# Expert units placed inside the attention steps, and row scatters in whole runs, in a one-core attention and mixture-of-experts kernel

## The chip, the cores and the metric

The kernel runs on one core of one Trainium2 chip. A core has five engines that work side by side and wait for each other by semaphores: TensorE (PE in the rows; its weight loads are PEld), VectorE (DVE), ScalarE (ACT), GpSimd (POOL) and SyncE (SP). Data moves between HBM and the on-chip memory by DMA. Here SP issues the plain transfers and POOL issues the indirect ones (scatters). The metric is the device time of one execution in microseconds (us), as the median of several runs.

## The reference, cut to what matters

`x` has 8 batches of 1024 tokens with 128 channels.

```python
# attention, 16 heads of 8 channels, phi(x) = elu(x) + 1
qkv = (x @ W_qkv + b_qkv).reshape(b, s, 3, H, D)
pq, pk = (_phi(q), _phi(k))
kv = jnp.einsum('bshd,bshm->bhmd', pk, v)
z = 1.0 / (jnp.einsum('bshd,bhd->bsh', pq, pk.sum(axis=1)) + 1e-06)
attn = jnp.einsum('bshd,bhmd,bsh->bshm', pq, kv, z)
...
# feed-forward part: router, top 2 of 8 experts, and a shared expert
logits = xn @ gate_w.T
tk_probs, tk_idx = jax.lax.top_k(probs, TOP_K)
out = _swiglu(xf, sWg, sWu, sWd)
```

To `out` each token's two experts add their own `_swiglu` (inner width 256) with the token's weights. A residual sum and a layer norm stand around the attention and around the feed-forward part.

## The kernel before, in words

**Steps.** The program first runs eight attention steps, one for each batch (`step(s)`, a function of that name on each engine). Step s makes keys and values (`keys_values`, L687/L688), the sums over keys (L693) and the attention (`attn`, L641) of batch s. In between it runs the shared expert (`shared`, L705 for gate and up, L728 for down) and the router (transposes of u L740, `logits` L747, `ranks` L757 to L760) of batch s-1, and the transposes and queries of batch s+1 (L661, L676). VectorE works through a list with numbered positions, `main`; other generators (`phi`, `x_stats`, `weights`, `router`, `slots`, `products`) take turns at positions that tables such as `ROUTER_AT` give. Each engine runs its own instructions strictly in order.

**Rows and units.** When a batch is routed (`slots` on VectorE, semaphore `slots_ready`), POOL scatters its rows to their experts' regions in HBM (`scatter`, L597, 16 indirect DMAs for a batch, 8 tiles by 2 experts). An expert unit is 256 rows of one expert: SP loads the rows (`load_unit`, L444) and the gate and up weights (`load_weights`, L439). PE transposes the rows (L836) and makes gate and up (`gate_up`, L847) and, two units later, down (`down`, L857). ACT copies the transposed rows (L1041), takes the silu of the gate (L947) and scales the result y (L1055). DVE multiplies silu and up (the "hidden", L1236). POOL scatters y to the tokens' places (`scatter_y`, L607, 2 indirect DMAs a unit).

**Order before.** 72 units run behind the eight steps. The first 32 (`N1`) go by one table that is made from the first five batches. They run with the routing of batches 6 and 7 between them, and the shared expert of these two batches (`late_stages`) stands after unit 7 and after unit 31 with no unit beside it. The last 40 units go by a second table; their first rows wait until all rows of all eight batches have landed and the pads are written. Units alternate between two gate banks (`bank_g`) and two up banks (`bank_p`). From unit 53 (`C_FROM`) DVE also runs the final layer norm, 3 pieces a unit, and part of the norm's scaling runs on ACT from units 62 and 67 (`C_NORM_FROM`). The rest of the norm and the stores follow the last unit.

**POOL before.** For batches 0 to 4 a scatter issues four and then waits for all four. From batch 5 on, each waits for the one two before it (`WINDOW`). The row scatters of batches 6 and 7 stand between the y scatters of units (`SCATTER_AFTER`), so the y of the units behind them wait in the same queue.

## Time and profile before

| | us |
|---|---|
| median of 3 runs | 512.54 (508.98 to 515.64) |
| span of the profiled execution | 584.1 |
| PE busy | 451.5 (77%) |
| DVE busy | 330.8 (57%) |
| ACT busy | 273.5 (47%) |
| POOL busy | 273.7 (47%) |

The profiled execution is longer than the runs without a profile. Its time is told by the chain of waits: the chain of work that ended last, followed back step by step. A row of the chain gives a start, a length and what the time was spent on.

### The profile page before, as it was taken

The page shows a single profiled execution, that of the slowest core. Times are in us where ns is not written, and L with a number is a line of the kernel's source. Part 1 is how long each engine was busy: PE and PEld are TensorE (multiplying, and loading weights), DVE is VectorE, ACT ScalarE, POOL GpSimd, SP SyncE. Part 2 cuts the span into 40 slices and gives each one's busy share as a digit, 9 for nine tenths or more (in the row PEclk, how much of TensorE's full clock was granted, in tenths as well). Part 3 has the DMA queues.
Part 4 walks back from the last instruction along what each step waited for, and adds up shares of the span by engine and source line. Part 5 has one row for each costly group of instructions (what it writes and reads, how often), then busy time and mean ns, then how long its engine had stood idle before and what let it go on. Part 6 is the DMA issues. An engine that isn't in the chain of part 4 may idle for free.

```text
span 584.1 us, 9487 instructions
## 1 busy us (share of the span) xinstructions
PE 451.5 (77%) x2583; PEld 359.8 (62%) x2592; DVE 330.8 (57%) x1408; ACT 273.5 (47%) x633; POOL 273.7 (47%) x328
## 2 busy tenths in 40 slices
PE   5877997888888887798856999613899988898710
PEld 5545665656566565586645989511598877797610
DVE  7696968787877779255611258200232221995587
ACT  4535564655555555146314465200353444246573
POOL 4000055554545454555664555676035665566650
PEclk9997999999999999799997899955999989799955
DMA  7950011111101110565153555441155557885636
GB/s 253 312 205 2 0 43 40 37 42 36 42 31 47 36 42 33 173 173 157 58 148 102 150 162 162 146 128 64 40 154 157 161 153 226 305 303 152 238 111 239
DMA packets 41910, 73.92 MB, mean 127 GB/s; under 512 B 8835, under 2 KB 23814, under 8 KB 40838
## 3 DMA queue, kind: packets, MB, share of 16 engines
q1 hardware_dynamic: 33158, 54.48, 30.8%
q0 software_dynamic: 8704, 18.89, 8.9%
q8 instruction: 19, 0.31, 0.2%
q14 instruction: 29, 0.24, 0.1%
HBM read 45.82 MB, written 27.53 MB: 126 GB/s over the span
## 4 chain that ended last, share of the span: by engine, by line
PE 44%; DVE 16%; another core or an unknown queue 13%; issue 8%; DMA 7%; ACT 6%; SPq 5%; POOL 1%; POOLq 0%; DVEq 0%; ACTq 0%
PE bank_g L847 8%; PE bank_p L847 7%; PE bank_h L857 6%; PE bank_p L641 3%; PE bank_t L747 3%; PE bank_g L705 3%; PE bank_h L705 3%; PE bank_t L836 3%; DVE st_r L1156 3%; DVE keep L1270 2%; PE bank_g L728 2%; DMA keep<-in_L_attn_x 2%; PE bank_p L688 2%; DMA slots_dram<-keep 2%
## 5 line engine op out<-in xcount | busy, mean ns | idle before, releaser
L597 POOL DMA_INDIRECT slots_dram<-u_rows,slot_i x128 | 124.2, 970 | 170.2 <-DVE u_rows L1408 92.4
L857 PE MATMUL bank_h<-wdn,hid_s 128*128 x576 | 80.1, 284 | 10.1 <-ACT att L1055 4.8
L857 PEld LDWEIGHTS bank_h<-wdn,hid_s 128*128 128x128 f32 x576 | 78.8, 200 | 14.0 <-issue 10.0
L847 PE MATMUL bank_g<-xbT,wgu_slots 128*128 128x256 f32 x288 | 77.9, 395 | 6.7 <-DMA wgu_slots<-wgu_dram 5.3
L847 PE MATMUL bank_p<-xbT,wgu_slots 128*128 128x256 f32 x288 | 77.8, 394 | 3.0 <-issue 2.1
L1236 DVE TENSOR_TENSOR hid_s<-act_s,bank_p 128x512 f32<-128x512 f32 x36 | 24.7, 686 | 84.4 <-ACT act_s L947 48.5
L847 PEld LDWEIGHTS bank_p<-xbT,wgu_slots 128*128 128x128 f32 x288 | 56.8, 199 | 12.7 <-issue 2.9
L607 POOL DMA_INDIRECT routed_dram<-pk,yi x40 | 38.9, 973 | 51.9 <-ACT pk L1055 42.5
L847 PEld LDWEIGHTS bank_g<-xbT,wgu_slots 128*128 128x128 f32 x288 | 51.1, 198 | 12.3 <-issue 5.9
L607 POOL DMA_INDIRECT routed_dram<-pqT,yi x40 | 42.3, 1056 | 24.7 <-ACT pqT L1055 14.6
L1236 DVE TENSOR_TENSOR hid_s<-q_e,bank_p 128x512 f32<-128x512 f32 x36 | 24.6, 683 | 40.4 <-ACT q_e L947 18.7
L607 POOL DMA_INDIRECT routed_dram<-att,yi x32 | 30.7, 960 | 19.8 <-ACT att L1055 11.3
L947 ACT ACTIVATE act_s<-bank_g 128x512 f32<-128x512 f32 x36 | 21.7, 602 | 38.0 <-PE bank_g L847 18.8
L607 POOL DMA_INDIRECT routed_dram<-wgu_slots,yi x32 | 31.6, 986 | 16.9 <-ACT wgu_slots L1055 9.9
L1041 ACT ACTIVATE xbT<-bank_t 128x256 f32<-128x256 f32 x72 | 27.8, 389 | 20.1 <-PE bank_t L836 9.4
L688 PE MATMUL bank_p<-wqkv,xnT 128*128 128x256 f32 x128 | 35.9, 380 | 0.0
L1247 DVE TENSOR_TENSOR hid_s<-act_s,bank_h 128x512 f32<-128x512 f32 x16 | 10.8, 680 | 37.4 <-remote 32.7
L1156 DVE BATCH_NORM_STATS2 st_r<-keep 128x6 f32<-128x128 f32 x128 | 30.2, 281 | 2.3 <-DMA keep<-in_L_attn_x 1.8
L705 PE MATMUL bank_g<-uT,swgu 128*128 128x512 f32 x56 | 30.7, 631 | 1.0 <-issue 1.0
L705 PE MATMUL bank_h<-uT,swgu 128*128 128x512 f32 x56 | 28.4, 610 | 0.0
L1055 ACT ACTIVATE att<-bank_h,yw 128x128 f32<-128x128 f32 x32 | 10.1, 370 | 37.2 <-remote 32.4
L947 ACT ACTIVATE q_e<-bank_g 128x512 f32<-128x512 f32 x36 | 21.8, 606 | 12.0 <-PE bank_g L847 5.8
(285 smaller groups left out, 918.7 us busy)
## 6 DMA issues: line engine op xcount, KB each, us to landing
wgu_slots<-wgu_dram SPq DMA_DIRECT2D x72, 256.0 KB
xn<-slots_dram SPq DMA_DIRECT2D x36, 144.0 KB
v<-slots_dram SPq DMA_DIRECT2D x36, 144.0 KB
keep<-in_L_attn_x SPq DMA_DIRECT2D x8, 512.0 KB, 3.9
pair_rows<-routed_dram SPq DMA_DIRECT2D x4, 1024.0 KB
out_dram<-keep SPq DMA_DIRECT2D x7, 512.0 KB
wgu_dram<-keep SPq DMA_DIRECT2D x2, 1024.0 KB, 5.3
slots_dram<-u_rows,slot_i POOLq DMA_INDIRECT x128
```

Of the source, the lines that this page charges most:

```text
L597: g.indirect_dma_start(slots_dram, bass.IndirectOffsetOnAxis(ap=slot_i[par][:, c * NT + t:c * NT + t + 1], axis=0), u_row[par][:, t, :], N ...
L607: g.indirect_dma_start(routed_dram, bass.IndirectOffsetOnAxis(ap=yi[:, h % (2 * YB), at:at + 1], axis=0), yb[h % YB][:, at, :], None).then ...
L641: mm(bank_p[i % 2][:, 256 * h:256 * h + E + HEADS], pqT[:, t * P:(t + 1) * P], kvm[:, :], start=h == 0, stop=False)
L688: last = mm(o, xnT[:, t * P:(t + 1) * P], wqkv[:, E:3 * E], start=False, stop=True)
L705: last = mm(bank[:, :], swgu[:, which * INTER + c * P:which * INTER + (c + 1) * P], uT_at(m)[:, half * 512:(half + 1) * 512], start=True, ...
L747: last = mm(bank_t[1][:, t * NE:(t + 1) * NE], uT_at(k)[:, t * P:(t + 1) * P], gate_c[:, :], start=True, stop=True)
L847: last = mm(bank[i % 2][:, c * W:(c + 1) * W], w_unit(i)[:, which * INTER + c * P:which * INTER + (c + 1) * P], xbT[:, i % XDEEP, :], star ...
L857: last = mm(bank[:, t * E:(t + 1) * E], hid[:, i % XDEEP, c * W + t * P:c * W + (t + 1) * P], wdn[:, ds(e, 1), c * E:(c + 1) * E].rearrang ...
L947: A(act_g[n % XDEEP], bank_g[n % 2][:, :], ACT.Silu).then_inc(silu, 1)
L1041: A(xbT[:, n % XDEEP, :], x_bank(n)[:, 0:W], ACT.Copy).then_inc(xbT_sb, 1)
L1156: k = inc(v.bn_stats(st(t), src(t)))
L1236: v.tensor_tensor(hid[:, n % XDEEP, :], act_g[n % XDEEP], bank_p[n % 2][:, :], ALU.mult).then_inc(hid_sb, 1)
```

## The change

Steps 0 to 3 stay, except that a small table of units is made on DVE in step 3. Steps 4 to 8 become mixed (`mixed(s)`; step 8 has no attention of its own, only the shared expert and the router of batch 7). Each mixed step has 12 slots: 8 expert units and 4 pieces of the shared expert, in the order `ORDER` (`L_ORDER` in step 8). The units of step s come from batches that were routed two steps earlier or more; six small tables replace the one first table, and a last table (24 places) holds the rest. There are 71 units: 40 in mixed steps, 8 behind them, then 23. All mixed units use one gate bank and one up bank, one bank for the transposed rows and one for y. POOL issues the 16 row scatters of batch s-2 at the front of step s in one run, each waiting for the one four before it, and then the y of units, three units behind. SP loads the next step's rows in the middle of a step, behind a wait for the row scatters. The final norm starts at unit 61 and its early scaling at unit 68. Buffers are laid out anew so that attention and units can be alive at the same time. Cut to its core:

```diff
-XDEEP = 4
...
+RING = 4
...
+ORDER = ("e", "e", "e", "s", "s", "e", "e", "s", "s", "e", "e", "e")
+L_ORDER = ("e", "e", "e", "e", "s", "s", "s", "s", "e", "e", "e", "e")
...
-C_LOAD_AT = (51, 53, 55, 57, 59)
-C_FROM = 53
+C_LOAD_AT = (60, 61, 62, 63, 64)
+C_FROM = 61
 C_STRAND = 3
-C_NORM_FROM = {0: 62, 1: 67}
+C_NORM_FROM = {0: 68}
...
+M_HIDDEN_AT = (26, 33, 38, 48, 53, 58, 62, 66, 70, 76, 80, 86)
...
+        def gate_bank(k):
+
+            return gate_banks[k % 2 if k >= PLAIN else 0]
...
+                for half in range(2):
+                    if j < LISTS and i == (ROWS_AT if j < LISTS - 1 else LAST_ROWS_AT)[half]:
...
+                        rows_landed(min(j + 3, B))
+                        for at in range(half * HALF, half * HALF + HALF):
+                            load_unit((j + 1) * QU + at)
...
+            def scatter(k, i):
+                if i == 0:
+                    pool.wait_ge(slots_ready, k + 1)
...
+                if at >= LANES:
+                    pool.wait_ge(lane_out[i % LANES], 16 * (at // LANES))
...
-            for k in range(SEVENTH):
-                scatter(k, k % 2)
-            for n in range(SCATTER_AFTER[0]):
-                scatter_y(n)
-            scatter(SEVENTH, SEVENTH % 2)
...
+            for s in range(MIX, PLAIN_STEP + 1):
+                for n in range((s - MIX) * QU, (s - MIX) * QU + QU):
+                    every = Y_EVERY if s < PLAIN_STEP else Y_EVERY_LAST
+                    for i in range(n % QU * every, min(n % QU * every + every, 2 * NT)):
+                        scatter(s - 2, i)
+                    if n >= Y_BEHIND:
+                        scatter_y(n - Y_BEHIND)
...
+            def gate_up(k, n):
+
+                pe.wait_ge(w_in[n % WSLOTS], 16 * (n // WSLOTS) + 16)
+                pe.wait_ge(xbT_sb, n + 1)
+                f = MIX + k // PER_STEP
+                for bank, which, ready, read in ((gate_bank(k), 0, gate_ps, silu), (up_bank(k), 1, up_ps, hid_sb)):
+                    if k % PER_STEP == 0 and f < B:
+                        pe.wait_ge(pk_sb, 4 * f + which + 1)
+                    elif k:
+                        pe.wait_ge(read, k if k <= PLAIN else k - 1)
...
+            def mixed(s):
...
+                for i, (k, n, piece) in enumerate(slots):
+                    if has(s) and i == SUMS_SLOT:
+                        sums(s)
...
+                    if piece is None:
+                        if n + MIX_AHEAD < first + QU:
+                            transpose_x(n + MIX_AHEAD)
+                        gate_up(k, n)
+                    else:
+                        shared_gate_up(k, m, *piece)
...
+                    if DOWN_AFTER <= i < PER_STEP - 1:
+                        down_of(i - DOWN_AFTER)
```

**POOL, all its scatters.** Before, from the first row scatter to the y of unit 19 (the buffers `pk`, `pqT`, `wgu_slots` and `att` are the four places of y):

```order
L597 DMA slots_dram<-u_rows,slot_i 69632x144 x96
L607 DMA routed_dram<-pk,yi 24576x128 x8
L597 DMA slots_dram<-u_rows,slot_i 69632x144 x16
L607 DMA routed_dram<-pqT,yi 24576x128 x8
L607 DMA routed_dram<-wgu_slots,yi 24576x128 x8
L607 DMA routed_dram<-att,yi 24576x128 x8
L607 DMA routed_dram<-pk,yi 24576x128 x8
L597 DMA slots_dram<-u_rows,slot_i 69632x144 x16
```

With the change, all of them (`pair_rows` is here the buffer of all four places of y):

```order
L655 DMA slots_dram<-u_rows,slot_i 69632x144 x48
L665 DMA routed_dram<-pair_rows,yi 24576x128 x10
L655 DMA slots_dram<-u_rows,slot_i 69632x144 x16
L665 DMA routed_dram<-pair_rows,yi 24576x128 x16
L655 DMA slots_dram<-u_rows,slot_i 69632x144 x16
L665 DMA routed_dram<-pair_rows,yi 24576x128 x16
L655 DMA slots_dram<-u_rows,slot_i 69632x144 x16
L665 DMA routed_dram<-pair_rows,yi 24576x128 x16
L655 DMA slots_dram<-u_rows,slot_i 69632x144 x16
L665 DMA routed_dram<-pair_rows,yi 24576x128 x16
L655 DMA slots_dram<-u_rows,slot_i 69632x144 x16
L665 DMA routed_dram<-pair_rows,yi 24576x128 x68
```

The y of the first 37 units move in among the row scatters, 5 to 8 units at a time, and the last 68 scatters, those of units 37 to 70, stand behind the rows of batch 7.

**PE, the middle of a step, at the logits.** Before, in step 3, from the second half of u's transposes to the first ranks (`uT` and `swgu` are the shared expert's input and weights):

```order
L740 MATMUL bank_t0<-ident,u_rows 128x128 x4
L747 MATMUL bank_t1<-gate_c,uT 128x8 x8
L705 MATMUL bank_g1<-uT,swgu 128x512
L705 MATMUL bank_h1<-uT,swgu 128x512
L705 MATMUL bank_h0<-uT,swgu 128x512
L705 MATMUL bank_g1<-uT,swgu 128x512
L728 MATMUL bank_g0<-swdn,hid_s 128x128 x8
L757 MATMUL bank_t1<-oh_bf,tri 128x64
```

With the change, in step 4, from the logits on (`wdn` and `wgu_slots` are an expert's weights, `xb1` its rows):

```order
L892 MATMUL bank_g0<-uT,swgu 128x512
L892 MATMUL bank_h0<-uT,swgu 128x512
L909 REGISTER_ALU x2
L909 ISA
L909 MATMUL bank_h1<-wdn,hid_s 128x128
L909 ISA
L909 MATMUL bank_h1<-wdn,hid_s 128x128 x3
L870 MATMUL bank_g1<-ident,xb1 128x128 x2
L884 MATMUL bank_g0<-xbT,wgu_slots 128x256 x2
L884 MATMUL bank_h0<-xbT,wgu_slots 128x256 x2
L870 MATMUL bank_g1<-ident,xb1 128x128 x2
L884 MATMUL bank_g0<-xbT,wgu_slots 128x256 x2
```

The pieces of the shared expert moved from four banks to the pair `bank_g0` and `bank_h0`, which the units between them use as well, and downs and transposes of units now stand between a gate and the next gate.

**DVE, the attention's division in a mixed step.** Before, in step 6, the four pairs of tiles follow each other (`zr` is the reciprocal), and the shared expert's hidden stands behind them:

```order
L1255 RECIPROCAL zr<-bank_p 128x32
L1259 TENSOR_TENSOR att<-bank_p,zr 128x128 x2
L1255 RECIPROCAL zr<-bank_p 128x32
L1259 TENSOR_TENSOR att<-bank_p,zr 128x128 x2
L1247 TENSOR_TENSOR hid_s<-act_s,bank_h 128x512
L1156 BN_STATS st_a<-att 128x6 x3
```

With the change, in step 5, from the second pair on (`unit_pack`, `own_terms`, `own_f`, `before_i` and `own_i` belong to the table of units):

```order
L1389 RECIPROCAL zr<-bank_p 128x32
L1605 TENSOR_REDUCE own_f<-own_terms 128x1
L1607 SCALAR_TENSOR_TENSOR before_i<-unit_e 128x1
L1393 TENSOR_TENSOR work<-bank_p,zr 128x128 x2
L1610 CAST own_i<-own_f 128x1
L1611 TENSOR_SCALAR before_i<-before_i 128x1
L1389 RECIPROCAL zr<-bank_p 128x32
L1614 TENSOR_TENSOR unit_pack<-own_i,before_i 128x1
L1393 TENSOR_TENSOR work<-bank_p,zr 128x128 x2
L1370 TENSOR_TENSOR hid_s<-act_s,bank_h 128x512
L1389 RECIPROCAL zr<-bank_p 128x32
L1393 TENSOR_TENSOR work<-bank_p,zr 128x128 x2
```

A unit's hidden (`hid_s`) has its fixed place between the third and the fourth pair of the division, and the table's small instructions stand among them.

## Rows read from the trace of the kernel before

**Rows 1.** The core's span and its mean granted clock.

```profile
core 0: 584.1 us, clock 0.913
```

**Rows 2.** The chain of waits, its shares of the span.

```profile
by line: another core or an unknown queue 12.5%; issue 7.7%; PE bank_g L847 7.5%; PE bank_p L847 6.6%; PE bank_h L857 5.9%; PE bank_p L641 2.9%; PE bank_t L747 2.9%; PE bank_g L705 2.7%; PE bank_h L705 2.6%; PE bank_t L836 2.5%; DVE st_r L1
```

**Rows 3.** The chain's long pieces by time: start, length, what it was.

```profile
...
248.02 1.71 PE bank_g L847 x4
...
259.84 2.53 another core or an unknown queue
...
274.63 1.10 PE bank_g L705 x2
...
287.79 0.86 PE bank_g L847 x4
...
377.91 32.52 another core or an unknown queue
...
421.56 0.87 PE bank_g L847 x4
...
447.44 3.89 another core or an unknown queue
...
475.62 2.56 DMA wgu_slots<-wgu_dram
478.29 1.88 PE bank_g L847 x4
...
550.09 3.84 another core or an unknown queue
...
562.79 2.26 DMA routed_dram<-pqT,yi
```

**Rows 4.** PE by time in step 4: start, length; in brackets the idle before.

```profile
131.81 0.28 PE L687 MATMUL bank_p<-bias_bf,ones_bf 128*128 128x256 bf16 x1 [0.61 <-DVE pqT L1217]
...
140.15 0.66 PE L740 MATMUL bank_t<-ident,u_rows 128*128 128x128 f32 x4 [1.43 <-issue]
...
148.09 1.88 PE L705 MATMUL bank_h<-uT,swgu 128*128 128x512 f32 x4
149.80 1.02 PE L705 MATMUL bank_g<-uT,swgu 128*128 128x512 f32 x2
150.97 2.05 PE L728 MATMUL bank_g<-swdn,hid_s 128*128 128x128 f32 x16
154.05 0.20 PE L757 MATMUL bank_t<-oh_bf,tri 128*128 128x64 bf16 x1 [1.03 <-issue]
```

**Rows 5.** One attention step: busy time of each engine, clock, DMA share.

```profile
127.20:158.00 30.80, 26.70 (x156) 18.61 (x157) 24.25 (x124) 17.71 (x37) 15.55 (x17) 1.00 0.12 40
```

**Rows 6.** PE by time, two neighbouring units among the last 40.

```profile
436.65 1.03 PE L847 MATMUL bank_g<-xbT,wgu_slots 128*128 128x256 f32 x4
...
439.49 1.03 PE L847 MATMUL bank_g<-xbT,wgu_slots 128*128 128x256 f32 x4
```

**Rows 7.** DVE by time: the last unit's hidden, a table's small instruction.

```profile
550.43 0.69 DVE L1236 TENSOR_TENSOR hid_s<-q_e,bank_p 128x512 f32<-128x512 f32 x1 [1.39 <-PE bank_p L847]
...
561.66 0.17 DVE L1168 TENSOR_TENSOR mean_r<-st_r 128x16 f32<-128x16 f32 x1
```

**Rows 8.** POOL by time: batch 7's rows, then y in one run.

```profile
351.00 0.96 POOL L597 DMA_INDIRECT slots_dram<-u_rows,slot_i  x1 [1.55 <-DVE u_rows L1408]
...
376.30 0.96 POOL L607 DMA_INDIRECT routed_dram<-pqT,yi  x1 [0.30 <-issue]
...
405.39 0.96 POOL L607 DMA_INDIRECT routed_dram<-att,yi  x1 [0.30 <-issue]
```

**Rows 9.** SP's queue by time: issue of four units' rows.

```profile
409.68 3.47 SPq L444 DMA_DIRECT2D v<-slots_dram  x4
```

**Rows 10.** ACT by time: the last y, then the norm's scaling.

```profile
557.13 0.63 ACT L1055 ACTIVATE pqT<-bank_h,yw 128x128 f32<-128x128 f32 x2 [1.27 <-PE bank_h L857]
557.64 8.56 ACT L1065 ACTIVATE keep<-keep,shift,r_c 128x128 f32<-128x128 f32 x22
```

More of the change, by code:

```diff
@@ new lines, in slots_of, with own_ring @@
+        def slots_of(step):
+            j, shared, unit = step - MIX, 0, (step - MIX) * QU
+            for i, what in enumerate(order(j) if step < PLAIN_STEP else ("e",) * QU):
+                k = j * PER_STEP + i
+                if what == "e":
+                    yield k, unit, None
+                    unit += 1
+                else:
+                    yield k, None, (shared // 2, shared % 2)
+                    shared += 1
+        def own_ring(m):
+            return 0 <= m < MIX - 1
@@ new lines, in gate_up @@
+            def gate_up(k, n):
[7 more added lines that the diff above has]
+                        pe.wait_ge(read, k if k <= PLAIN else k - 1)
+                    for c in range(IC):
+                        last = mm(bank[:, c * W:(c + 1) * W], w_unit(n)[:, which * INTER + c * P:which * INTER + (c + 1) * P], xbT[:, n % RING, :], start=True, stop=True)
+                    last.then_inc(ready, 1)
@@ new lines, in shared_gate_up, with y_bank_read @@
+            def shared_gate_up(k, m, half, c):
+                pe.wait_ge(uT_sb, 2 * m + half + 1)
+                for bank, which, ready, read in ((gate_bank(k), 0, gate_ps, silu), (up_bank(k), 1, up_ps, hid_sb)):
+                    pe.wait_ge(read, k)
+                    mm(bank[:, :], swgu[:, which * INTER + c * P:which * INTER + (c + 1) * P], uT[:, half * 512:(half + 1) * 512], start=True, stop=True).then_inc(ready, 1)
+            read_of = {}
+            def y_bank_read(bank, done, count):
+                if bank.name in read_of:
+                    pe.wait_ge(*read_of[bank.name])
+                read_of[bank.name] = done, count
@@ new lines, in _ @@
+            for n in range(PLAIN_UNIT, N1):
+                plain(LISTS - 1, n, e)
+            load_pack(LISTS)
+            for i in range(X_AHEAD):
+                transpose_x(N1 + i)
+            for n in range(N1, UNITS):
+                if n % QU == 0:
+                    e = group_experts()
+                plain(n // QU, n, e)
+                if n % QU == PACK_AT and n // QU + 1 < GROUPS:
+                    load_pack(n // QU + 1)
+            for n in range(UNITS - DOWN_AFTER, UNITS):
+                down(n, e[n % QU])
@@ L1575, in closing @@
-            def closing(m, tail):
-                yield from slots(m, m % 2)
-                for _ in tail:
-                    yield
-                dv.wait_ge(slots_ready, B)
-                v.tensor_copy(total_bf[:, :], total[:, :]).then_inc(oh_ready, 1)
-                yield
-            def second_last(m):
-                yield from slots(m, m % 2)
-                yield from weights(m, m % 2)
-            def some(strand, count):
-                for _ in range(count):
-                    next(strand)
-                    yield
+                yield from numbers(N1, TABLE)
```

992 lines of the change are left out of this document (527 added, 465 removed).

## The prediction

> **What bounds the kernel now.** I read first the span and clock, then the chain of waits with its shares and its pieces in order of time, then PE, DVE, POOL, SP and ACT by time at the places that the change touches.
>
> The profiled execution spans 584.1 us [rows 1], 71.6 more than the median of 512.54. The chain explains the difference: 12.5% of it, 73.0 us, is "another core or an unknown queue" [rows 2], time in which an engine waits and the profile shows no work that releases it. 584.1 - 73.0 = 511.1, so the runs without a profile behave as if these waits were hardly there. I make the sum against this quiet time of 511.1 and read the result as a difference to the median (1.4 us lies between them).
>
> Behind the start-up, the quiet chain has three parts. The middle runs from the start of step 4 at 131.8 [rows 4] to the first of the last 40 units at 421.6 [rows 3]: 289.8 us, of which six unknown pieces (2.53 is the first and 32.52 the last of them [rows 3]) are 53.2, so 236.6. It holds four steps, two shared experts that stand alone, and 32 units. The end runs from 421.6 to 584.1: 162.5, less five unknown pieces (3.89 the first, 3.84 the last [rows 3], 16.9 in all) 145.6. It holds 40 units and a tail of 33.7 behind the start of the last hidden at 550.4 [rows 7]. What lies ahead is 131.8 less about 3 of the 73.0 that are left, 128.9.
>
> In a step PE is the busiest engine, but not full: 26.70 of 30.8 us [rows 5], and this counts overlapping ends. Four shared matmuls last 1.88 by their rows while the next one starts after 1.71 [rows 4], so the busy time stands for 24.3 (26.70 x 1.71 / 1.88) to 26.7 of work. I take 25.5, which leaves 5.3 idle in each step; three of its pieces are 0.61 behind DVE, 1.43 and 1.03 of issue [rows 4]. The units run at PE's pace: one starts 2.84 behind the other [rows 6].
>
> **The change part by part.**
>
> *The start.* The small table in step 3 adds some 25 to 40 dependent instructions to DVE's list, each 0.17 long [rows 7]. DVE is busy for 24.25 of 30.8 [rows 5]. Bounds: nothing (all in DVE's idle time) and 6 (all on the path); I take 2.5, since they sit among positions at which DVE waits for others. 128.9 + 2.5 = 131.4.
>
> *Mixed steps 4 to 7.* Work on PE: 25.5 + 8 x 2.84 = 48.2. If units fill none of the idle time, a step is 30.8 + 22.7 = 53.5. Most of the idle pieces get a cover: between the sums over keys and the attention now stands a slot of matmuls (1.43 goes), and the ranks stand five slots behind the logits (1.03 goes). What stays is the head of a step, where keys and values need the queries' exponentials from ACT, the sums need the last keys from DVE and the first up bank needs the keys read out of it. I leave 1.8 of the 5.3, so 50.0 for a step; step 4 has no two downs ahead of it and takes 49. Steps 4 to 7: 49 + 150 = 199.
>
> The other engines in 50 us: DVE 24.25 + 8 x 0.69 [rows 5, 7] + some 42 small table instructions at 0.17 (7.1) + 8 small ones for the units' indices, about 38. POOL: in one run a scatter comes 1.27 behind the other (29.09 us over 23 distances from 376.30 to 405.39 [rows 8]), so 16 + 16 need 40.5. Both fit, DVE with the smaller reserve, because its order is fixed.
>
> *Step 8.* The shared expert alone took 13.2 with its waits (274.63 to 287.79 [rows 3]); its work is about 11. With 22.7 for units, 3 for transposes, logits and ranks and 2 of waits: 38.5. The middle with 40 units is then 199 + 38.5 = 237.5, against 236.6 for 32 units before.
>
> *Eight plain units:* 22.7.
>
> *Rows of batch 7.* The next 23 units wait for them. They are routed near the end of DVE's list of step 8, and POOL must first place the y of unit 36; I put the first row scatter at the end of step 8. 16 x 1.27 = 20.3, then 2.26 for a landing [rows 3], 3.5 for SP to issue four units' rows [rows 9] and 2.56 for weights whose issue is queued behind them on SP [rows 3]: 28.6, against 22.7 of plain units, so PE waits 5.9, and the first unit behind an idle PE is slower by 1 to 2 (a gate of 1.88 follows a wait where others take 0.87 [rows 3]). I take 7. From below: 1, if the rows are routed 5 us earlier. From above: 12, since the 16 rows of batch 7 before needed 25.3 (351.00 to 376.30 [rows 8]) with two in flight and could with four too.
>
> *23 units:* 65.3. The pair loads for the final norm stand on SP ahead of weights and wait for the y of 56 units, as they did before (a PE wait for weights of 2.56 stands there [rows 3]): 4, between 0 and 8.
>
> *The tail.* The norm's work on DVE starts with unit 61 instead of 53, over 10 units instead of 19, and on ACT one group instead of two is scaled early. Behind the last y, ACT already scales 22 tiles in 8.56, 0.39 each [rows 10]; the 16 tiles that fall behind it cost up to 6.2. DVE's share lies beside them. From 0 to 6.2 I take 3.8: 37.5.
>
> Sum: 131.4 + 237.5 + 22.7 + 7 + 65.3 + 4 + 37.5 = 505.4, against 511.1. That is 5.7 less; from the median of 512.5 it gives **507**. The gain is one unit fewer (2.8) and the idle of four steps and two lone shared experts that units fill, some 14 in all; the wait for batch 7 and the longer tail give two thirds of it back.
>
> **A rule against the change.** The 40 mixed units have one gate and one up bank. A gate in the next slot waits for the silu of this one, an up for the hidden (0.69 [rows 7]) of this one. Before, two banks alternate, and units follow at 2.84 with nothing idle [rows 6]; no run here shows one bank. The Trainium skill, "Perfetto Trace Analysis", section "Matmuls", says that independent matmul groups should rotate through different PSUM banks, so that emptying one lies beside the next group's matmuls. By it each of the 12 slots would show some of the hidden's time, up to 8 us in a step, and the sum would go towards 540. I don't take it, since a down and a transpose stand between an up and the next up along with the next gate: 2.84 less 0.87 leaves 1.97 for a hidden of 0.69.
>
> **The rivals.**
>
> *A, the steps at PE's pace (faster).* Waits of a step go to nothing (48.2, four times 1.8 less) and the rows of batch 7 come with a wait of 1 to 3. That is 7 + 4 to 6 less, **495**. For it: no engine but PE has over 41 of 50 us. Against it: three hand-overs at a step's head go PE, ACT, DVE, PE one after the other.
>
> *B, the single banks bind (slower).* DVE's hidden has a fixed place between the attention's division, the table and the router, each of which waits for PE or ACT. If it comes late, the next up waits, and with it all that PE has behind it. If a half of the slots lose one hidden (0.69), a step loses 4.1 more; if all do, 8.3. For four steps and step 8 that is 20 to 40: **527** at the low end. It decides (2% over the median, 522.8) from 15.8 us on, 3.2 in a step or 0.26 in a slot. For it: DVE is busy for about 38 of 50, in order. Against it: the reserve of 1.97 less 0.69.
>
> *C, the unknown waits count (faster).* They stand where POOL places scatter behind scatter; the longest, 32.5, lies in the run of 24 from 376.30 to 405.39 [rows 3, 8]. If the runs without a profile hold some 10 us of them, and the change ends this run by ordering POOL anew, the time falls to about **495** without A. Against it: the quiet time meets the median without them.
>
> *D, POOL bounds the end.* From the first row of batch 7 it needs 20.3 + 68 x 1.27 = 106.7, and 21.3 follow a last scatter (562.79 to 584.1 [rows 1, 3]): 128. PE's way from there is 22.7 + 7 + 65.3 + 4 + 37.5 = 136.5. It would bind from 1.37 for a scatter on, and at the 1.58 of batch 7's rows before it would add 18: **525**.
>
> **How the numbers follow.** My case (500 to 516) has 0.45, A 0.28, B 0.17, C 0.05, D 0.05. About 2% is what a measurement of this kernel can tell from no change: under 502.3 is faster, over 522.8 slower. A and C and the low edge of my case give 0.37 faster; B and most of D with a little of my case 0.20 slower; 0.43 stays within. The range leaves out the ends of A and B: 490 to 526; that of my case alone is 500 to 516.
>
> **What would show it.** In the profile after: from one step's keys and values to the next 50 us (48 for A, over 53 for B), with PE's idle at the head and not in front of each up. For B, idle before the up matmuls that ends by DVE's hidden. For the rows of batch 7: one PE wait of about 7 ahead of the last 23 units, with slower matmuls behind it. POOL's 16 rows about 20 long. The last hidden 37 ahead of the end. The unknown waits may again lengthen the profiled span, and then only what is left of it counts. I am wrong if the steps differ from 50 by over 3, or if a wait stands where I see none: weights or rows for a step's units that come late from SP, whose queue waits for row scatters in the middle of each step.

## The result and the profile after

The changed kernel takes 516.82 us (median of 4 executions, 515.86 to 519.66) against 512.02 (508.98 to 515.64) of the kernel before on the same chip: a ratio of 1.0122, interval 1.0063 to 1.0181. It is slower by 1.2% by this ratio, and by 4.8 us between the medians. The forecast was 507, a gain of 1%: the time lies in the range, and the direction is wrong.

The profiled execution spans 517.9 us (the kernel before [rows 1]: 584.1). It is the longest of the four, 519.66 us as a run and so 2.8 above the median, and this is part of the differences in the table below. Its chain of waits has no entry for another core or an unknown queue any more (before: 12.5% [rows 2]). The shares of the span by engine in that chain:

```profile
PE 50%; DVE 24%; POOL 8%; DMA 6%; issue 6%; ACT 4%; SPq 1%; DVEq 0%; POOLq 0%
```

Busy time by stretch of the changed kernel answers to [rows 5]. Columns: stretch and its length, busy us (and instructions) of PE, PE's weight loads, DVE, ACT and POOL, granted clock, DMA share, GB/s. The first three are steps 4 to 6, then step 8, the eight plain units, the wait for the rows of batch 7, and the last 23 units up to the last hidden:

```profile
129.92:179.48 49.56, 47.81 (x293) 38.80 (x294) 30.47 (x159) 26.27 (x61) 24.97 (x26) 1.00 0.40 117
179.48:229.49 50.01, 48.74 (x302) 39.61 (x301) 32.86 (x168) 28.83 (x69) 30.81 (x32) 1.00 0.37 111
229.49:279.72 50.23, 48.81 (x302) 39.61 (x301) 31.84 (x162) 28.83 (x69) 30.66 (x32) 1.00 0.37 111
...
329.51:374.17 44.66, 39.35 (x224) 30.65 (x223) 23.79 (x122) 22.32 (x48) 31.55 (x33) 0.96 0.37 114
374.17:396.15 21.98, 21.34 (x130) 19.11 (x128) 13.17 (x49) 11.05 (x28) 16.50 (x19) 1.00 0.61 189
396.15:403.49 7.34, 2.52 (x10) 1.08 (x9) 0.59 (x4) 2.16 (x6) 5.75 (x6) 0.69 0.67 189
403.49:479.69 76.20, 70.58 (x414) 64.19 (x414) 37.12 (x110) 36.04 (x96) 54.54 (x56) 0.94 0.73 236
```

Against the terms of the forecast's sum:

| term | forecast | after | difference |
|---|---|---|---|
| start of step 4 | 131.4 | 129.92 | -1.5 |
| steps 4 to 7 (129.92 to 329.51) | 199 | 199.6 | +0.6 |
| step 8 | 38.5 | 44.66 | +6.2 |
| eight plain units | 22.7 | 21.98 | -0.7 |
| wait for batch 7's rows | 7 | 7.34 | +0.3 |
| 23 units and the pair loads | 69.3 | 76.2 | +6.9 |
| behind the last hidden | 37.5 | 38.2 | +0.7 |
| sum | 505.4 | 517.9 | +12.5 |

The steps came out as forecast, with PE busy for 48.7 of 50.0 us by its rows, which count overlapping ends; two terms near the end did not. What happens in the last one stands on DVE and PE by time (start, length; in brackets the idle before and what ended it). DVE:

```profile
445.24 0.69 DVE L1370 TENSOR_TENSOR hid_s<-act_s,bank_p 128x512 f32<-128x512 f32 x1 [2.15 <-PE bank_p L884]
453.12 1.22 DVE L1828 TENSOR_TENSOR work<-work 128x1024 f32<-128x1024 f32 x1 [7.19 <-DMA work<-routed_dram]
...
456.04 0.67 DVE L1370 TENSOR_TENSOR hid_s<-work,bank_h 128x512 f32<-128x512 f32 x1
```

PE:

```profile
456.76 1.93 PE L884 MATMUL bank_h<-xbT,wgu_slots 128*128 128x256 f32 x4 [3.98 <-DVE hid_s L1370]
...
480.79 1.62 PE L909 MATMUL bank_h<-wdn,hid_s 128*128 x6 [2.49 <-DVE hid_s L1370]
```

L1828 is the final norm's first sum. It waits 7.19 us for the load of the first pair, and as DVE works in order, the hidden of the next unit (456.04) stands behind it; PE then waits 3.98 and later 2.49 for hiddens. From 453.12 on, DVE has next to no reserve left:

```profile
453.12:515.38 62.26, 23.33 (x130) 20.92 (x130) 58.94 (x191) 31.85 (x84) 21.82 (x21) 0.70 0.58 219
```

58.94 of 62.26 us are busy, with the norm and the last hiddens. So the end follows the norm's first sum by 517.9 - 453.12 = 64.8 us, and a PE that is earlier does not shorten this (experiment 4). What holds that sum is its load. On SP's queue, and then in the chain, where nothing but SP's queue lies between PE's up of unit 60 and the load:

```profile
443.04 0.33 SPq L498 DMA_DIRECT2D wgu_slots<-wgu_dram  x1
444.15 0.33 SPq L503 DMA_DIRECT2D xb<-slots_dram  x1
444.79 0.33 SPq L516 DMA_DIRECT2D work<-routed_dram  x1
```

```profile
441.43 0.88 PE bank_h L884 x4
...
444.79 8.31 DMA work<-routed_dram
```

The load has two conditions. It needs the y of unit 55, which POOL places, and in SP's program it stands at unit 60 (`C_LOAD_AT`), behind SP's wait for PE's up of that unit. POOL by time shows batch 7's rows, then y with no pause:

```profile
373.41 0.96 POOL L655 DMA_INDIRECT slots_dram<-u_rows,slot_i  x1 [0.64 <-DVE u_rows L1542]
...
392.36 0.96 POOL L655 DMA_INDIRECT slots_dram<-u_rows,slot_i  x1 [0.30 <-issue]
393.62 0.96 POOL L665 DMA_INDIRECT routed_dram<-pair_rows,yi  x1 [0.30 <-issue]
...
440.36 0.96 POOL L665 DMA_INDIRECT routed_dram<-pair_rows,yi  x1 [0.30 <-issue]
```

The sixteen rows start 1.26 us apart (18.95 over 15 distances). The y of unit 55 is issued at 440.36; by the 2.16 to 4.27 us that such a y took to land in the runs below, it is there between 442.5 and 444.6. SP issues weights behind the up of unit 60 at 443.04, a unit's rows at 444.15, and the load at 444.79 with no wait between. So in this execution PE's way to unit 60 holds the load, and POOL is ready up to 2 us ahead of it.

The theory that the experiments set out with gave the load to POOL. It is called P, L, or, for its last link, N: **POOL's scatters (batch 7's rows, then y) hold the start of the pair load, and the load and some 64 us of DVE's norm give the end.** As the chain shows, its first half is not what this execution does; experiment 1 tests how far it is from it. Its rivals, called Q and R in the expectations, put the loss elsewhere: PE's way (step 8, the waits of the last units) sets the end, or the later norm costs nothing and the mixing itself does. What came out of them is the last link of P, with PE's way and POOL's close together ahead of it.

### The profile page after: what moved, and what is told of

Same layout as the page of the kernel before. It is cut to its first block, busy times and chain, and to the rows that moved or that the text cites. A ratio compares the mean times of both kernels' runs of the same rounds, so it can differ in the third digit from the quotient of the medians.

```text
span 517.9 us, 9625 instructions
## 1 busy us (share of the span) xinstructions
PE 435.0 (84%) x2578; PEld 350.5 (68%) x2578; DVE 339.9 (66%) x1560; ACT 273.6 (53%) x629; POOL 267.1 (52%) x325
## 4 chain that ended last, share of the span: by engine, by line
PE 50%; DVE 24%; POOL 8%; DMA 6%; issue 6%; ACT 4%; SPq 1%; DVEq 0%; POOLq 0%
POOL slots_dram L655 7%; PE bank_h L909 6%; PE bank_g L884 6%; PE bank_h L884 6%; PE bank_g L892 3%; PE bank_h L892 3%; DMA slots_dram<-u_rows,slot_i 3%; PE bank_h L919 3%; PE bank_t L813 2%; DVE keep L1404 2%; PE bank_p L701 2%; PE bank_p L884 2%; DVE hid_s L1370 2%; PE bank_p L754 2%; DVE keep L1886 2%
## 5 line engine op out<-in xcount | busy, mean ns | idle before, releaser
L665 POOL DMA_INDIRECT routed_dram<-pair_rows,yi x142 | 138.0, 972 | 53.5 <-issue 37.2
L1370 DVE TENSOR_TENSOR hid_s<-act_s,bank_h 128x512 f32<-128x512 f32 x68 | 46.5, 683 | 85.5 <-PE bank_h L884 57.5
L884 PE MATMUL bank_h<-xbT,wgu_slots 128*128 128x256 f32 x224 | 60.1, 392 | 9.2 <-DVE hid_s L1370 9.2
L1139 ACT ACTIVATE pair_rows<-bank_h,yw 128x128 f32<-128x128 f32 x102 | 31.9, 364 | 67.0 <-PE bank_h L909 66.7
L909 PE MATMUL bank_h<-wdn,hid_s 128*128 x408 | 57.5, 287 | 4.1 <-DVE hid_s L1370 2.5
L884 PEld LDWEIGHTS bank_h<-xbT,wgu_slots 128*128 128x128 f32 x224 | 42.7, 194 | 18.3 <-DVE hid_s L1370 12.7
L884 PE MATMUL bank_p<-xbT,wgu_slots 128*128 128x256 f32 x120 | 28.4, 379 | 0.0
L754 PE MATMUL bank_p<-wqkv,work 128*128 128x256 f32 x96 | 28.3, 395 | 0.0
L1064 ACT ACTIVATE xn<-keep,nb_r,r_r 128x128 f32<-128x128 f32 x60 | 26.0, 484 | 0.6 <-DVE nb_r L1441 0.6
L884 PEld LDWEIGHTS bank_p<-xbT,wgu_slots 128*128 128x128 f32 x120 | 21.7, 191 | 2.3
```

The costliest lines, as they stand in the source:

```text
L665: g.indirect_dma_start(routed_dram, bass.IndirectOffsetOnAxis(ap=yi[:, h % (2 * YB), at:at + 1], axis=0), yb[h % YB][:, at, :], None).then ...
L754: last = mm(o, xnT[:, t * P:(t + 1) * P], wqkv[:, E:3 * E], start=False, stop=True)
L884: last = mm(bank[:, c * W:(c + 1) * W], w_unit(n)[:, which * INTER + c * P:which * INTER + (c + 1) * P], xbT[:, n % RING, :], start=True, ...
L909: last = mm(y_bank(n)[:, t * E:(t + 1) * E], hid[:, k % RING, c * W + t * P:c * W + (t + 1) * P], wdn[:, ds(e, 1), c * E:(c + 1) * E].rear ...
L1064: ins = A(xn[:, t, 0:E], kept(f, t * E, (t + 1) * E), ACT.Identity, bias=nb_r[par][:, NT + t:NT + t + 1], scale=r_r[par][:, 2 * NT + t:2 * ...
L1139: A(yb[h % YB][:, at, :], y_bank(n)[:, t * E:(t + 1) * E], ACT.Copy, scale=yw[:, h % (2 * YB), at:at + 1]).then_inc(y_sb, 1)
```

## The experiments

They ran in three groups (e, f and g); each ratio is to the kernel before on the same chip (medians 510.24, 510.75 and 509.29). The changed kernel's own ratio is 1.0122 (1.0063 to 1.0181). Executions of one kernel differ by 2 to 4 us to either side, and the profiled one can be any of them, so differences of under 0.5% between two variants are not told apart, and two profiles are compared by what waits for what rather than by their spans.

**1. POOL later, in the changed kernel.** 24 chained memsets stand on POOL behind batch 7's rows (the line that makes their semaphore is left out here and in 2).

```diff
+                    if s == PLAIN_STEP and n % QU == 0:
+                        for a in range(24):
+                            g.memset(tri[:, :], 1.0).then_inc(slow, 1)
+                            pool.wait_ge(slow, a + 1)
```

> The changed kernel, with 24 memsets of a finished constant (0.2 us each and a wait behind each, some 5 to 8 us in all) on POOL between batch 7's sixteen row scatters and the y of unit 37. Rows land as before, only y comes later. Theory P: from batch 7's rows on POOL sets the end, since it places without a pause from 373.4 to 456 us and the first pair load of the final norm waits for the y of unit 55; then the time grows by what the memsets take, 5 to 8 us, to 522 to 525. Theory Q: PE's own waits (step 8 at 44.7 us where 38.5 was forecast, and the hidden that waits behind the norm) made the miss, and POOL's delay is slack: then the time stays at 517 within 1.

Measured: 522.44 us, 1.0214 (1.0169 to 1.026). POOL by time, then DVE:

```profile
395.86 6.24 POOL L678 MEMSET tri<- 128x128 bf16 x24
```

```profile
457.40 1.22 DVE L1833 TENSOR_TENSOR work<-work 128x1024 f32<-128x1024 f32 x1 [9.13 <-DMA work<-routed_dram]
```

6.24 us on POOL, at a place on which no rows and no unit depend, move the ratio from 1.0122 to 1.0214, 4.7 us of 510. The end is again 63.9 behind the norm's first sum. The load is issued at 452.17, and in the chain it now stands behind the landing of unit 55's y:

```profile
449.35 2.63 DMA routed_dram<-pair_rows,yi
...
452.17 5.20 DMA work<-routed_dram
```

So a later y moves the end, and Q's claim that POOL's delay is slack falls. But the delay had some slack to use up: SP issues the unit's rows at 446.48, 2.3 later than in the changed kernel, so the load would have gone out 2.3 later by PE's way and goes out 7.4 later. POOL's part is 5.1; its y, relative to PE, is 6.7 later. The 1.6 between them is what POOL has in reserve in the changed kernel, where PE's way holds the load.

**2. The same in the kernel before.**

```diff
             scatter(B - 1, (B - 1) % 2)
+            for a in range(24):
+                g.memset(tri[:, :], 1.0).then_inc(slow, 1)
+                pool.wait_ge(slow, a + 1)
```

> The kernel before, with the same 24 memsets on POOL behind batch 7's row scatters. Theory P says that the change made POOL the bound of the end, and that it was not before: the time of before stays within 1 to 2 us of 512. If POOL sets the end of the kernel before as well, it grows by 5 to 8 us.

Measured: 515.94 us, 1.0103 (1.0056 to 1.0151); I expected no change. DVE by time:

```profile
431.96 1.25 DVE L1679 TENSOR_TENSOR pair_rows<-pair_rows 128x1024 f32<-128x1024 f32 x1 [11.15 <-DMA pair_rows<-routed_dram]
```

The norm's first sum waits 11.15 us for its load here too. In this kernel the load stands at unit 51 and needs the y of unit 47. That y (424.37 in the chain, 2.22 to its landing) comes right ahead of the load at 426.67, and SP, which issued the rows before it at 416.17, has waited for it. So POOL holds the load here. That it does so without the memsets as well is an estimate: SP's wait of some 10 us is longer than the 6.24 that were put in. Behind the sum things differ from the changed kernel. The end is 514.3 - 431.96 = 82.3 us behind it, since the norm starts at unit 53 and lies among more units; DVE is busy for 65.94 of the 80.04 us to 512.00, and the chain goes on through later pair loads, and from 456.87 to 481 through PE's units. My forecast of no change had left POOL's y out of the chain.

**3. The later norm alone, in the kernel before.** The pair loads, the norm and its early scaling get the changed kernel's places, and the first two stores are no longer early; nothing else is changed. The load still needs only the y of unit 47.

```diff
-STORED_FIRST = 2
+STORED_FIRST = 0
-C_LOAD_AT = (51, 53, 55, 57, 59)
-C_FROM = 53
+C_LOAD_AT = (60, 61, 62, 63, 64)
+C_FROM = 61
-C_NORM_FROM = {0: 62, 1: 67}
+C_NORM_FROM = {0: 68}
```

> The kernel before, with the final norm of the changed one: its pair loads from unit 60, its work on DVE from unit 61 (before 51 and 53), its early scaling on ACT of one group from unit 68, no early stores. Theory N: what the mixed steps gain is given back because the norm's DVE work starts 8 units later and the end then hangs on DVE; this alone then makes the kernel before slower by 5 to 9 us, to 516 to 520. Rival R: DVE's norm work had room in either place, and the loss is in the routing of batch 7 and the wait for its rows; then the kernel before stays within 2 us of 510.

Measured: 514.72 us, 1.0075 (1.0046 to 1.0104), that is +4.0: short of N's 516, and not the nothing of R. This small part of the change costs most of what the whole of it costs. Its profile (span 515.0) has no unknown waits and is the better picture of the kernel before its norm. DVE and SP by time, and two pieces of the chain:

```profile
450.81 1.23 DVE L1675 TENSOR_TENSOR pair_rows<-pair_rows 128x1024 f32<-128x1024 f32 x1 [5.00 <-DMA pair_rows<-routed_dram]
```

```profile
444.67 0.33 SPq L457 DMA_DIRECT2D pair_rows<-routed_dram  x1
```

```profile
441.31 0.88 PE bank_p L847 x4
...
444.67 6.12 DMA pair_rows<-routed_dram
```

The end lies 64.2 us behind the sum, as in the changed kernel (64.8), and the load is issued at the same time, 444.67 against 444.79, behind PE's up of unit 60 in both. POOL has no part in it here: the y of unit 47 was issued at 416.79. ACT's scaling, which I had priced, does not end it either: its last two groups wait 5.09 and 5.61 us for DVE. And PE by time: the unit with 22 more behind it starts here

```profile
409.06 1.03 PE L847 MATMUL bank_g<-xbT,wgu_slots 128*128 128x256 f32 x4
```

and in the changed kernel, after the wait for batch 7's rows, here

```profile
397.71 0.44 PE L870 MATMUL bank_g<-ident,wgu_slots 128*128 128x128 f32 x2 [1.55 <-DMA wgu_slots<-slots_dram]
...
403.49 2.07 PE L884 MATMUL bank_g<-xbT,wgu_slots 128*128 128x256 f32 x4 [1.23 <-DMA wgu_slots<-wgu_dram]
```

So with 23 units to go in both the mixing has PE 5.6 us ahead. Two things use this up before the load. The first unit behind the wait takes 5.69 us to the next gate (409.18) instead of 2.84, which leaves 2.7. And the load stands at unit 60 in both, with 10 more units behind it in the changed kernel and 11 here, which is one unit of 2.84: the ups of unit 60 are at 441.43 and 441.31. The last hiddens, which stand behind the norm on DVE, start at the same time too (479.4 without the mixing, 479.69 with it).

**4. The norm two units later, in the changed kernel.** This takes the wait for the load off DVE's way and gives PE its hiddens.

```diff
-C_FROM = 61
+C_FROM = 63
-C_NORM_FROM = {0: 68}
+C_NORM_FROM = {0: 70}
```

> The changed kernel with the norm's DVE work from unit 63 instead of 61 (its early scaling from unit 70), so that the hiddens of units 62 and 63 no longer stand behind DVE's wait for the first pair load (7.2 us). Theory N: the end hangs on the landing of the pair load (453 us) and DVE's work behind it, which stays; the time stays at 517 within 2. Theory Q (PE's wait of 4.0 us there and the low clock behind it are lost time): 511 to 513.

Measured: 517.53 us, 1.0126 (1.0082 to 1.017), no difference. DVE by time:

```profile
453.41 1.23 DVE L1828 TENSOR_TENSOR work<-work 128x1024 f32<-128x1024 f32 x1 [1.20 <-DMA work<-routed_dram]
```

The load's wait is down from 7.19 to 1.20, and the last hidden starts at 474.80 instead of 479.69, 4.9 us earlier. The end is where it was, because the norm's first sum is (453.41 against 453.12), and DVE is busy for 57.85 of the 60.09 us behind it. What PE loses behind the load (3.98 and 2.49 us of waits, most of the larger miss in the table) decided nothing.

**5. Less in front of the rows and of y(55).** Four variants of the changed kernel try to get the load issued earlier. The first moves the large table in step 8 to later positions, out of the way of batch 7's routing:

```diff
-L_TABLE_AT = tuple(range(2, 44))
+L_TABLE_AT = tuple(range(28, 70))
```

> The changed kernel, with the small table of step 8 at positions 28 to 69 of DVE's list instead of 2 to 43, so that the u rows of batch 7 (ready at 343.4 us), on which PE waits at the low clock, come some 4 us earlier. Theory Q (PE's waits in step 8 count): step 8 is 4 us shorter and so is the whole, 513. Theory P: batch 7's row scatters start only when POOL has placed the y of unit 36 at 372.8, which does not move, so PE gains in step 8 and loses the same ahead of the last 23 units: 516 to 517.

515.95 us, 1.0108 (1.0074 to 1.0142): no gain that can be told, the rows start at 375.66 (373.41 before the edit). The second has this too, and batch 6's weights and exponentials moved up into step 7:

```diff
-                    if has(m) and not has(s) and i == L_EXP_SLOT:
+                    if s == B - 1 and i == 9 or has(m) and not has(s) and i == L_EXP_SLOT:
                         router_exp(m)
...
-                if has(m) and has(s):
+                if has(m) and s < B - 1:
                     router_exp(m)
...
-                        (weights(s - 2, par), M_WEIGHTS_AT),
+                        (weights(s - 2, par) if early else nothing(), M_WEIGHTS_AT),
...
-                        (nothing() if early else weights(s - 1, 1 - par), L_WEIGHTS_AT)]
+                        (nothing() if s < B - 1 else weights(s - 1, 1 - par), (79, 80, 81, 82, 84) if early else L_WEIGHTS_AT)]
```

> As the run with the later table, and the router's exponential and the weights of batch 6 inside step 7 instead of at the front of step 8, so that POOL starts batch 6's rows some 6 us earlier (it was idle for 6.1 us ahead of them). Theory P: with both POOL and the routing of batch 7 earlier, batch 7's rows start about 4 to 5 us earlier, and the end moves with them: 512. Theory Q: no more than the run with the later table gives, since two more loads of ACT's tables stand in step 7: 513 to 515.

518.22 us, 1.0145 (1.0101 to 1.0188): missed. POOL by time shows why the rows did not come earlier:

```profile
370.36 0.96 POOL L665 DMA_INDIRECT routed_dram<-pair_rows,yi  x1 [3.82 <-ACT pair_rows L1139]
371.63 0.96 POOL L665 DMA_INDIRECT routed_dram<-pair_rows,yi  x1 [0.31 <-issue]
373.22 0.96 POOL L655 DMA_INDIRECT slots_dram<-u_rows,slot_i  x1 [0.64 <-DVE u_rows L1542]
```

POOL waits 3.82 us for a y that stands ahead of the rows. The third leaves the table where it was, routes batch 7 earlier, and puts this y behind the rows:

```diff
-L_WEIGHTS_AT = (63, 64, 65, 67, 68)
+L_WEIGHTS_AT = (56, 57, 58, 59, 60)
...
-                    if n >= Y_BEHIND:
-                        scatter_y(n - Y_BEHIND)
+                    if n >= Y_BEHIND and n not in (PLAIN_UNIT - 2, PLAIN_UNIT - 1):
+                        for y in (n - Y_BEHIND,) if n != PLAIN_UNIT else (n - 5, n - 4, n - 3):
+                            scatter_y(y)
```

> The changed kernel with the weights of batch 7 at positions 56 to 60 of DVE's list of step 8 instead of 63 to 68, and the y of units 35 and 36 behind batch 7's row scatters on POOL instead of ahead of them: the rows start at about 369 instead of 373.4 us, without any change on PE. Theory N with POOL ahead of it: rows, y of unit 55, pair load and the norm all come 4 us earlier, 513. Theory Q: PE's wait for the rows shrinks by 4 us, but the wait at the norm takes it again only in part: also about 513 to 515. If POOL and the rows are off the path: 517.

516.69 us, 1.0127 (1.0095 to 1.0159): none either. Its profiled execution, the shortest of the six, spans 512.9 and has the sum at 449.01 (512.9 - 449.01 = 63.9). My expectation had forgotten that the y's that are put behind the rows still stand ahead of y(55): POOL's work up to that point is the same. The fourth takes the third together with the edit to step 7 of the second (the lines shown for both, without the second's table):

```diff
-L_WEIGHTS_AT = (63, 64, 65, 67, 68)
+L_WEIGHTS_AT = (56, 57, 58, 59, 60)
...
+                    if s == B - 1 and i == 9 or has(m) and not has(s) and i == L_EXP_SLOT:
```

> The changed kernel with both ways to bring batch 7's rows forward: batch 6's weights in step 7 (POOL starts batch 6's rows earlier) and batch 7's weights at positions 56 to 60, with the y of units 35 and 36 behind batch 7's rows. Theory L: the first sum of the norm on DVE starts at 446 to 449 us instead of 453 and the end comes 64 us behind it, 510 to 513 in the profile. If the end does not hang on it: 517.

518.02 us, 1.0173 (1.0134 to 1.0212). POOL by time:

```profile
368.56 0.95 POOL L655 DMA_INDIRECT slots_dram<-u_rows,slot_i  x1 [8.30 <-DVE u_rows L1543]
```

The rows start 4.8 us earlier than in the changed kernel, but at the price of 8.30 us of idle time on POOL ahead of them, and the load is issued at 444.20, where it was. The span of the profiled execution, 513.8, is close above the 510 to 513 that I expected, but it is the shortest of its six, and the median shows no gain. In the four variants the load goes out at 447.13, 444.03, 443.99 and 444.20, against 444.79: none of these orders moves it by a microsecond to the better. In the first the chain comes to the load from PE's up of unit 60 again. In the other three it comes from the landing of unit 55's y, which POOL issues at 440.24, 439.53 and 440.95 (440.36 before the edits), while SP is earlier than it was (the unit's rows at 443.39, 441.82 and 442.33, against 444.15). So where PE's way was shortened by up to 2.3 us, POOL took over the load, since none of the variants takes work from POOL ahead of y(55).

**6. The rows not in a run.** The row scatters of batches 2 to 6 go between the y of units, two ahead of each unit's y; batch 7's stay in one run.

```diff
-Y_EVERY = 16
+Y_EVERY = 2
```

> The changed kernel with the sixteen row scatters of a batch spread over a step in steps 4 to 8, two ahead of each unit's y, instead of in one run at the front (batch 7's still in one run). The rows then land some 40 us behind a step's front instead of 22, while SP wants to load the next step's rows in the middle of it and has the next weights queued behind. If the run at the front is what lets the steps go at 50 us, a step grows by 5 to 10 us and the whole by 20 to 40, to 537 to 557; if rows have slack, the time stays at 517.

Measured: 523.74 us, 1.0264 (1.0218 to 1.0311), about 7 us more than with the run, and less than I expected. PE by time:

```profile
408.95 2.07 PE L884 MATMUL bank_g<-xbT,wgu_slots 128*128 128x256 f32 x4 [0.78 <-DMA wgu_slots<-wgu_dram]
```

The first of the last 23 units starts at 408.95 instead of 403.49, the pair load at 450.54 instead of 444.79, both later by 5.5 to 5.8. The runs at the front of the steps are worth their place.

**7. The row scatters alone, in the kernel before.** Here each scatter waits only for the fourth before it, as in the changed kernel, instead of for a whole group of four (batches 0 to 4) or the second before it (batches 5 to 7).

```diff
-                    if (i % LANES if k < FIRST else i) == 0 and at:
-                        for lane in lane_out:
-                            pool.wait_ge(lane, 16 * (at // LANES))
-                    if k >= FIRST and i >= WINDOW:
-                        pool.wait_ge(lane_out[(at - WINDOW) % LANES], 16 * ((at - WINDOW) // LANES + 1))
+                    if at >= LANES:
+                        pool.wait_ge(lane_out[i % LANES], 16 * (at // LANES))
```

> The kernel before with the change's row scatters alone: each scatter waits for the one four before it on its lane, instead of four and a wait for all four (batches 0 to 4) or two in flight (batches 5 to 7). Sixteen rows then take 20.3 instead of some 25 us. Theory L: in both kernels the end hangs on POOL, through the landing of the first pair load on which the norm's DVE work waits; POOL places nearly without a pause from batch 5's rows on, so 10 to 15 us less there bring the pair load 5 us earlier (then PE's pace of the units bounds it) and the time to 505 to 507. Rival: PE bounds the kernel before, and the time stays at 510 within 2.

Measured: 506.99 us, 0.9952 (0.9926 to 0.9977). DVE by time:

```profile
422.73 1.22 DVE L1672 TENSOR_TENSOR pair_rows<-pair_rows 128x1024 f32<-128x1024 f32 x1 [1.28 <-DMA pair_rows<-routed_dram]
```

DVE's wait for the load is down to 1.28, SP issues the load at 417.44 straight behind a unit's rows (416.80), and the kernel is 0.5% faster than before, within the 505 to 507 that I expected of the theory. With the norm one unit earlier on top of it:

```diff
-C_LOAD_AT = (51, 53, 55, 57, 59)
-C_FROM = 53
+C_LOAD_AT = (49, 51, 53, 55, 57)
+C_FROM = 52
-C_NORM_FROM = {0: 62, 1: 67}
+C_NORM_FROM = {0: 60, 1: 65}
```

> As the run with the change's row scatters in the kernel before, and the pair loads from unit 49 and the norm on DVE from unit 52 (51 and 53 before; the early scaling on ACT from units 60 and 65 instead of 62 and 67). Theory L: with POOL ahead, the pair load can be issued earlier, and the end moves with it by 1 to 3 us below the run without it: 503 to 506. Rival: no change against it.

Measured: 505.65 us, 0.9905 (0.9871 to 0.994), with the sum at 420.28, 2.45 earlier. Against the run without it the medians differ by 1.3 us and the intervals overlap. It is faster than both kernels: one part of the change is good by itself, and it is good at the link that P names, POOL's y ahead of the pair load.

**8. The single banks (rival B).** All units of the changed kernel, the plain and the last ones too, use one gate and one up bank.

```diff
-            return gate_banks[k % 2 if k >= PLAIN else 0]
+            return gate_banks[0]
...
-            return up_banks[k % 2 if k >= PLAIN else 0]
+            return up_banks[0]
...
-                        pe.wait_ge(read, k if k <= PLAIN else k - 1)
+                        pe.wait_ge(read, k)
```

> The changed kernel with one gate bank and one up bank for the last 31 units too, where two alternate. By the trace a down, a transpose and the next gate stand between an up and the next up (1.98 us) against some 0.9 for a hidden with its hand-over, so the units keep their 2.84 us and the time stays at 517 within 1. By the rule that independent groups of matmuls want different banks, each unit would show some of the silu's or the hidden's time, 0.3 to 0.7 us: 23 units beside the norm and 8 ahead of the rows give 5 to 15 us, 522 to 532.

Measured: 517.63 us, 1.0171 (1.0125 to 1.0217), not told apart from 1.0122. PE by time, the gates of neighbouring units:

```profile
408.96 1.03 PE L884 MATMUL bank_g<-xbT,wgu_slots 128*128 128x256 f32 x4
...
411.80 1.03 PE L884 MATMUL bank_g<-xbT,wgu_slots 128*128 128x256 f32 x4
```

2.84 us from unit to unit, as with two banks in [rows 6]: the down and the transposes between two ups hide the hidden's 0.69. The Trainium skill, "Perfetto Trace Analysis", section "Matmuls", says that independent matmul groups should rotate through different PSUM banks. This run breaks that rule, and its units show no price for it.

## Why the prediction was wrong

**Steps 4 to 7: right.** 199.6 against 199, the steps 49.6 to 50.2. The idle time that the rows show is near a step's head, where one up waits for a hidden, for 0.9 us or so:

```profile
191.53 1.13 PE L884 MATMUL bank_h<-xbT,wgu_slots 128*128 128x256 f32 x4 [0.89 <-DVE hid_s L1370]
```

**The single banks and unknown waits (B and C): rightly kept small.** The one wait above is all that a step shows of B, where it needed 3.2 in a step to decide. Of C nothing can be said but that the unknown waits are absent in every profile but that of before, and the time did not fall.

**The baseline of a step: mis-sized.** I priced a step before at 30.8 us [rows 5], from the profiled execution with the unknown waits. In the profile of experiment 3, which has the same steps and no such waits, they repeat in 28.8:

```profile
136.52 0.65 PE L740 MATMUL bank_t<-ident,u_rows 128*128 128x128 f32 x4 [1.43 <-DVE u_rows L1319]
...
165.37 0.66 PE L740 MATMUL bank_t<-ident,u_rows 128*128 128x128 f32 x4 [1.41 <-DVE u_rows L1319]
```

Taking out the waits that were marked as unknown did not take out all that this execution had in excess. A step and eight units were 28.8 + 22.7 = 51.5, and mixing them into 50.0 saves 1.5, not 3.5: 6 in four steps where "some 14 in all" had stood for steps and shared experts. That the quiet time of 511.1 met the median says nothing for its parts.

**Step 8: 6.2 too long.** "2 of waits" were 5.3 (44.66 less 39.35 of PE's work). PE by time, three of them:

```profile
337.05 1.13 PE L884 MATMUL bank_h<-xbT,wgu_slots 128*128 128x256 f32 x4 [1.27 <-DVE hid_s L1370]
...
343.47 0.66 PE L806 MATMUL bank_t<-ident,u_rows 128*128 128x128 f32 x4 [0.98 <-DVE u_rows L1453]
...
362.56 0.21 PE L821 MATMUL bank_t<-total_bf,ones_bf 128*128 128x72 bf16 x1 [0.99 <-DVE oh_bf L1519]
```

A step without keys and values has less work between the hand-overs from PE to DVE and back; this is my reading, not a test. Step 8 is on the way to the load, as PE's units and batch 7's rows stand behind it. Of a shorter way there experiment 5 shows only that POOL's y takes the load over after some 2 us.

**Rows of batch 7: right.** 7.34 against 7, POOL's run 20.2 against 20.3, the first gate 2.07 instead of 1.03 at a granted clock of 0.69 in that stretch.

**23 units, pair loads and tail: the step that failed.** I summed along PE to the last unit: 23 units at 2.84, "4, between 0 and 8" for weights queued behind the pair loads on SP, and a tail on ACT with "DVE's share lies beside them", 106.8 in all; from the first of these units to the end it took 114.4 (517.9 - 403.49). PE counts only to unit 60, where the pair load stands. The load's wait is on DVE (7.19), with the units' hiddens behind it, and DVE's norm is not beside anything: from its first sum it is 64 us almost without a pause, and this start, not PE's last unit, gives the end. In every kernel here with the norm at unit 61 or 63, the end follows the first sum by 62.7 to 65.5 us; with the norm at 52 or 53 by 82.3 to 84.8 (87.3 in the profile of before with its unknown waits). For the norm's later start I took 3.8 of up to 6.2 us, on ACT; it cost 4.0 alone, on DVE. That the size was right is luck.

**D (POOL bounds the end) was near, and mis-priced.** I compared POOL's last scatter with PE's last unit and gave it 0.05. POOL bears on the end earlier, at the y that the first pair load needs: unit 55's with the change, unit 47's before. Of the prediction's "wait for the y of 56 units, as they did before" only the first half holds. Experiments 2 and 7 show that it holds the load in the kernel before; in the changed kernel it is 1.6 us from doing so (experiment 1).

So the expected gain failed in two places. The lead was smaller than forecast: by the forecast's terms PE should be 13 to 15 us ahead with 23 units to go (128.9 + 236.6 and 17 units, 412 to 414, against 398.6), and it is 5.6 (experiment 3). Step 8's 6.2 and the baseline of four steps, 2 each, are more than this difference, so other terms erred the other way. And what lead there was did not reach the end, since it was gone at unit 60, where the load stands. The loss comes for the most part from the later place of the pair load and the norm, +0.75% of 1.2%. **Open** is the rest, about 0.5%, which the intervals don't separate from nothing. A candidate is the load itself: it took 8.31 us here, 6.12 in experiment 3, and 5.0 to 8.3 in the others of the changed kernel, and what sets its length was not tested. Open too is why the profiled execution of before had longer steps and unknown waits. Whether the mixing pays with an earlier norm was not tried: it would need the y's earlier on POOL and the load earlier in SP's queue, both at once, since the load alone would meet POOL's y within 2 us.

## What to carry to other kernels

Where several chains run to the end, sum each of them from its own start: here PE's units up to the place of a load in SP's queue, POOL's scatters up to the y that this load needs, and behind the load 64 us of DVE's norm, against which PE's last units have slack. Where two chains meet at one wait within 2 us, shortening one of them can gain no more than that. Before you move work that opens the last chain to a later place, ask what its engine still has to do behind it; and move a wait on an in-order engine only after looking at what stands behind it there. A profile whose span is far above the unprofiled time, as that of before here, can be off in more than the waits that it marks: look for a neighbouring kernel without them before pricing a saving of 2 us from it.

## What the runs showed of the hardware that I had not expected

Scatters go 1.26 us apart on POOL where each row scatter waits for the fourth before it, as they do for y, which has no such wait; with two in flight some wait for a landing (1.58 a piece in batch 7's run before [rows 8]). In the kernel before, the edit of experiment 7 was worth 0.5%. A load of 1 MB from the routed rows took from 5.00 us (experiment 5, the third variant, DMA share 0.88 in that stretch) to 8.31 (the changed kernel, 0.93). And one PSUM bank instead of two for gate and for up left the units at 2.84 us, with no difference in time that the runs can tell.
